# A differential-attention layer: one weighted sum of each segment made later, a shorter polynomial on VectorE, gates folded into two weights

## The edit

1. From unit 7 to unit 13 of a segment with VectorE's block the sums run one unit further behind: TensorE makes none in unit 7 and two in unit 14.
2. VectorE's polynomial has another form, with one operation fewer for the block. `share_rest` is cut in two functions, called one after the other.
3. The chain that normalizes a segment loses two operations; `subln` and `1 - LAMBDA_INIT` move into the output weights.
4. Both gates are multiplied into copies of the weights, `wo_gated` and `wf_gated`, once a batch; an output step's evacuation is one operation, not two.
5. The layer norm of the next chunk and its load move to earlier units in some bodies.
6. `shared` can return 2 (a second block for VectorE), if a sum of positive numbers is at most -1. That never holds, so the count stays at one block in 109 segments, and the code for a second block isn't reached.

```diff
+    D_UNIT, D_BEHIND, D_SECOND, D_LINKS = 6, 14, (10, 13), 5
+        return 2 if sum(light.get(step, 4) for step in steps) <= -1 and not normed else 1
+    def sums_at(body, u):
+        def over(v):
+            return v - LAG - (v >= 0 and shared(body * SEGS + v // NB) > 0 and MORE[0] <= v % NB < MORE[1])
+        return range(over(u - 1) + 1, over(u) + 1)
+
+    MORE = (D_UNIT + 1, 14)
...
                         for n in (PAIRS * u, PAIRS * u + 1):
                             scores(body, u, n)
-                        if u >= LAG:
-                            weighted(body, sums[u - LAG])
-                        elif gp > 0:
-                            weighted(body - 1, sums_before[u - LAG])
...
+                        for at in sums_at(body, u):
+                            if at >= 0:
+                                weighted(body, sums[at])
+                            elif gp > 0:
+                                weighted(body - 1, sums_before[at])
...
-                link.then(V.tensor_tensor(e_tmp[:, :, :], two, e_gate[:, gate:gate + 1, :].broadcast_to([P, 2, E]), ALU.mult))
-                V.tensor_tensor(dst[:, n0:n0 + 2, :], e_tmp[:, :, :], base[:, n0:n0 + 2, :], ALU.add).then_inc(e_evacuated, 1)
+                V.tensor_tensor(dst[:, n0:n0 + 2, :], two, base[:, n0:n0 + 2, :], ALU.add).then_inc(e_evacuated, 1)
...
+            def gate_weights(b):
+                if b == 0:
+                    dve.wait_ge(subln_loaded, NH // 2 * DMA)
+                    V.tensor_scalar(subln_sb[:, :], subln_sb[:, :], 1.0 - LAMBDA_INIT, None, ALU.mult).then_inc(subln_scaled, 1)
+                    dve.wait_ge(subln_scaled, 1)
+                dve.wait_ge(e_mod_loaded, (b + 1) * 2 * EC * DMA)
+                V.scalar_tensor_tensor(wo_gated[:, :, :], wo[:, :, :], subln_sb[:, 0:1], wo_gated[:, :, :], ALU.mult, ALU.mult)
+                V.tensor_tensor(wf_gated[:, :, :], wf[:, :, :], wf_gated[:, :, :], ALU.mult).then_inc(e_gated, 1)
...
-                link.then(V.tensor_tensor(d_y[:, :], d_y[:, :], d_n, ALU.subtract))
...
-                link.then(V.scalar_tensor_tensor(d_out, d_y[:, :], POLY[4], d_y[:, :], ALU.add, ALU.mult))
-                for i in (3, 2, 1):
-                    link.then(V.scalar_tensor_tensor(d_out, d_out, POLY[i], d_y[:, :], ALU.add, ALU.mult))
-                V.scalar_tensor_tensor(d_out, d_out, POLY[0], d_n, ALU.add, ALU.mult).then_inc(d_done, 1)
...
+                link.then(V.scalar_tensor_tensor(d_y[:, :], d_n, SHIFT, y, ALU.subtract, ALU.subtract))
...
+                link.then(V.scalar_tensor_tensor(out, d_y[:, :], -POLY[0], d_y[:, :], ALU.add, ALU.mult))
...
+                link.then(V.scalar_tensor_tensor(out, out, POLY[1], out, ALU.add, ALU.mult))
+                link.then(V.scalar_tensor_tensor(out, out, POLY[2], d_y[:, :], ALU.add, ALU.mult))
+                V.scalar_tensor_tensor(out, out, -POLY[3], d_n, ALU.add, ALU.mult).then_inc(d_done, 1)
...
-                link.then(V.tensor_scalar(seg_rc[:, :], seg_r[:, :], coef[:, 0:1], None, ALU.mult))
-                link.then(V.tensor_tensor(seg_w[:, :, :], seg_t[:, :, 0:VD], seg_rc[:, :].rearrange("p (c o) -> p c o", o=1).broadcast_to([P, NQ, VD]), ALU.mult))
+                link.then(V.scalar_tensor_tensor(seg_w[:, :, :], seg_t[:, :, 0:VD], coef[:, 0:1],
+                                                 seg_r[:, :].rearrange("p (c o) -> p c o", o=1).broadcast_to([P, NQ, VD]), ALU.mult, ALU.mult))
```

More of the change, by code:

```diff
@@ L13 @@
 P = 128
-POLY = [0.7355579137802124, 2.0393989086151123, 2.827145576477051, 2.613037347793579, 1.8219317197799683]
+POLY = [-2.135305643081665, 4.020981311798096, 4.626499652862549, -0.9490653276443481]
+SHIFT = 1.2185084819793701
 LEAD = 1.3595123291015625
-BIAS = (126.0 + LEAD) / 4.0
+BIAS = (126.0 + LEAD) / 4.0 - 64.0
 ROUND = 1.5 * 2.0 ** 21
@@ L119, in adaln_diff_attention, with norm_at @@
     E_LATE = [[2 * NG // 2 + 2 + 8 * tc + d for d in (0, 1, 3, 4, 5, 6)] for tc in range(NC - 1)]
+    def norm_at(body):
+        return (3 * NB + 14 if body < GP - 1 else BODY - 4)
     def outputs(p):
@@ L155, in steps_of @@
         return at
-    S_LINKS, E_LINKS, P_LINKS = 7, 6, 4
-    D_UNIT, D_BEHIND, D_LINKS = 6, 14, 6
+    S_LINKS, E_LINKS, P_LINKS = 6, 2, 4
+    D_UNIT, D_BEHIND, D_SECOND, D_LINKS = 6, 14, (10, 13), 5
     ALL_SEGS = B * GP * SEGS
@@ L166, in shared, with blocks_of @@
         turn = gp == GP - 1 and b < B - 1
-        return k % (GP * SEGS) > 0 and not (turn and seg >= 3)
+        if k % (GP * SEGS) == 0 or (turn and seg >= 3):
+            return 0
+        light = {("a", 0): 1, ("a", 1): 1, ("a", 6): 2, ("a", 7): 2, ("e", 0): 2, ("e", 2): 1, ("e", 3): 1, ("e", 4): 2, ("e", 5): 2}
+        steps = {step[0:3:2] for u, step in steps_of(k // SEGS).items() if u // NB == seg}
+        normed = norm_at(k // SEGS) // NB == seg and k // SEGS + 1 < (B - 1) * GP
+        return 2 if sum(light.get(step, 4) for step in steps) <= -1 and not normed else 1
+    def blocks_of(k):
+        first = (k * NB + D_UNIT) * PAIRS
+        return [first, first + PAIRS + 1][0:shared(k)]
     SHARES = [sum(shared(j) for j in range(k)) for k in range(ALL_SEGS + 1)]
@@ L172, in shared_unit, with merged_unit @@
         return shared(unit // NB) and unit % NB == D_UNIT
+    def merged_unit(unit):
+        return shared(unit // NB) > 1 and unit % NB == D_UNIT + 1
     def shared_block(n):
-        return n >= 0 and shared_unit(n // PAIRS) and n % PAIRS == 0
+        return n >= 0 and n in blocks_of(n // (PAIRS * NB))
     def shares_below(n):
@@ L180, in shares_below @@
             return 0
-        k, at = divmod(n, PAIRS * NB)
-        return SHARES[k] + (shared(k) and at > PAIRS * D_UNIT)
+        k = n // (PAIRS * NB)
+        return SHARES[k] + sum(m < n for m in (blocks_of(k) if k < ALL_SEGS else ()))
     def exps_below(n):
@@ L194, in sums_of @@
         if shared(k):
-            units.insert(units.index(D_BEHIND) + 1, D_UNIT)
+            units.insert(units.index(D_BEHIND + (shared(k) > 1)) + 1, D_UNIT)
         return units
@@ L264, in adaln_diff_attention @@
         coef = sb("coef", [P, 1])
-        subln_sb = sb("subln_sb", [2 * 32, VD])
+        subln_sb = sb("subln_sb", [P, 1])
         keys = [sb(f"keys{i}", [P, PAIRS, T], BF16) for i in range(2)]
@@ L273, in adaln_diff_attention @@
         seg_r = sb("seg_r", [P, CH // 32])
-        seg_rc = sb("seg_rc", [P, CH // 32])
         seg_w = sb("seg_w", [P, CH // 32, VD])
@@ L281, in adaln_diff_attention @@
         seg_rs = sb("seg_rs", [64, CH // 32])
-        seg_n = sb("seg_n", [64, CH // 32, VD])
         seg_a = sb("seg_a", [32, CH // 32, 2 * VD])
@@ L308, in adaln_diff_attention @@
         e_x = sb("e_x", [P, BPC, E])
-        e_gate = sb("e_gate", [P, 2, E])
+        wo_gated, wf_gated = (sb(f"w_{n}_gated", [P, EC, E]) for n in ("o", "f"))
         e_open_t = sb("e_open_t", [P, 1])
-        e_tmp = sb("e_tmp", [P, 2, E])
         e_x2 = sb("e_x2", [P, BPC, E])
@@ L341, in adaln_diff_attention @@
         p_x = (a_x, e_x)
-        p_rest = (a_rest[:, :], e_tmp[:, :, :].rearrange("p n e -> p (n e)"))
+        p_rest = (a_rest[:, :], wo_gated[:, :, :].rearrange("p c e -> p (c e)"))
         p_parts = (a_parts, probs[:, 0:2, :, :, :].rearrange("p u r h c -> p (u r h c)").bitcast(BF16)[:, 0:4 * PARTS * CH].rearrange("p (i k t) -> p i k t", i=4, k=PARTS))
@@ L363, in tail_bank, with probs_of, exps_of @@
             return aux if tc < NC - 1 else (pv, aux)[i % 2]
-        def probs_of(unit):
-            return d_probs if shared_unit(unit) else probs[:, RING_AT[unit] % PRING, :, :, :]
+        def probs_of(unit, pair):
+            return d_probs[:, pair, :, :] if shared_unit(unit) else probs[:, RING_AT[unit] % PRING, pair, :, :]
+        def exps_of(n):
+            unit, pair = n // PAIRS, n % PAIRS
+            return probs_of(unit + 1 if shared_unit(unit) and merged_unit(unit + 1) else unit, pair)
         sp_passed, pool_passed, pe_passed, dve_passed = (sem(f"{e}_passed") for e in ("sp", "pool", "pe", "dve"))
@@ L417, in adaln_diff_attention @@
         e_mod_loaded = sem("e_mod_loaded")
+        subln_loaded = sem("subln_loaded")
+        subln_scaled = sem("subln_scaled")
+        e_gated = sem("e_gated")
         e_product = sem("e_product")
@@ L510, in e_modulation @@
             def e_modulation(b):
-                for i in range(2):
-                    sp.dma_start(e_gate[:, i, :], mod_scr[bass.ds(b, 1), i, :].broadcast_to([P, E])).then_inc(e_mod_loaded, DMA)
+                if b > 0:
+                    sp.wait_ge(e_evacuated, b * (NC * E_STEPS))
+                for i, w in enumerate((wo_gated, wf_gated)):
+                    for c in range(EC):
+                        sp.dma_start(w[:, c, :], mod_scr[bass.ds(b, 1), i, :].broadcast_to([P, E])).then_inc(e_mod_loaded, DMA)
             def e_store(b, tc, evacuated):
@@ L571, in _ @@
```

(121 more changed lines are left out.)

## The computation

```python
# x: [4, 2048, 256], 16 heads of two halves of 8 features
mod = silu(c) @ wmod                       # sa, ca, ga, sb, cb, gb, per batch
ga, gb = sign * max(|.|, 0.25)             # the gates
h = layernorm(x) * (1 + ca) + sa
q, k, v = h @ Wq.T, h @ Wk.T, h @ Wv.T     # 32 half heads for q and k, 16 heads of 16 for v
aw = softmax(q * 8**-0.5 @ k.T)            # 2048 x 2048 for each batch and half head
aw = aw[:, :, 0] - lam * aw[:, :, 1]
attn = aw @ v
attn = rmsnorm(attn) * subln_w * (1 - LAMBDA_INIT)
x = x + ga * (attn @ Wo.T)
h = layernorm(x) * (1 + cb) + sb
x = x + gb * (h @ (ternary(Wf) * scale).T)
```

## Where the time went without the edit

| | |
|---|---|
| median of three runs | 3791.56 us (3791.15 to 3792.26) |
| profiled execution | 3791.86 us, span 3790.1 us |
| ScalarE (ACT) busy | 3707.0 us, 98% |
| TensorE (PE) busy | 3664.0 us, 97% |
| VectorE (DVE) busy | 2217.3 us, 59% |
| GpSimd (POOL) busy | 624.6 us, 16% |
| chain that ended last | ACT 55%, PE 29%, issue 13%, DVE 1% |
| granted TensorE clock, 120 to 3760 us | 1.00 |

### Profiler output for the unedited kernel

One profiled execution on the slowest core, in us unless ns is written; L12 is line 12 of the kernel. 1 busy time (PEld: TensorE's weight loads), 2 busy tenths in 40 slices (PEclk: granted clock), 3 DMA queues, 4 the chain that ended last, 5 costly groups with the idle time before them and its releaser, 6 DMA issues.

```text
span 3790.1 us, 76222 instructions
## 1 busy us (share of the span) xinstructions
PE 3664.0 (97%) x32110; PEld 932.0 (25%) x32110; DVE 2217.3 (59%) x3710; ACT 3707.0 (98%) x4075; POOL 624.6 (16%) x402
## 2 busy tenths in 40 slices
PE   7999999999999999999999999999999999999997
PEld 5222222122222222222222222222222222212222
DVE  7455666563266666666346666656534655655665
ACT  5999999999999999999999999999999999999996
POOL 5211212112121211212112121121201101101101
PEclk9999999999999999999999999999999999999999
DMA  7221121112212221121221312221114110300000
GB/s 260 55 51 35 39 55 37 42 35 67 45 38 48 60 54 43 47 53 55 47 54 44 67 37 45 49 68 43 48 36 85 43 43 14 62 5 14 21 20 24
DMA packets 132412, 188.21 MB, mean 50 GB/s; under 512 B 11120, under 2 KB 107168, under 8 KB 132056
## 3 DMA queue, kind: packets, MB, share of 16 engines
q1 hardware_dynamic: 131240, 182.39, 19.4%
q10 hardware_dynamic: 816, 0.79, 0.1%
HBM read 97.54 MB, written 85.40 MB: 48 GB/s over the span
## 4 chain that ended last, share of the span: by engine, by line
ACT 55%; PE 29%; issue 13%; DVE 1%; SPq 0%; POOL 0%; DMA 0%; DVEq 0%; POOLq 0%; ACTq 0%
ACT probs L893 53%; PE ps L1015 15%; PE ps L998 9%; PE ps L920 2%; ACT wmod_sb L893 2%; PE ps L928 1%; DVE seg_t L1341 1%; PE ps L914 1%; SPq L478 0%; PE ps L978 0%; DMA wmod_sb<-in_wmod_dram 0%; PE ps L965 0%; POOL a_rest L768 0%; POOL probs L775 0%; POOL e_tmp L768 0%
## 5 line engine op out<-in xcount | busy, mean ns | idle before, releaser
L893 ACT ACTIVATE probs<-ps 128x1024 f32<-128x1024 f32 x3878 | 3567.7, 1192 | 7.8 <-PE ps L998 7.3
L1015 PE MATMUL ps<-probs,values 128*32 128x512 f32 x14552 | 1939.2, 605 | 5.9 <-DVE seg_t L1341 1.9
L998 PE MATMUL ps<-queries,keys 51*128 51x512 bf16 x7680 | 1296.4, 385 | 76.2 <-DMA queries<-wmod_sb 6.1
L810 POOL TENSOR_TENSOR seg_rs<-seg_ms,neg_half 64x16 f32<-64x16 f32 x128 | 370.2, 2893 | 2350.1 <-DVE seg_ms L1350 2350.1
L998 PEld LDWEIGHTS ps<-queries,keys 51*128 51x128 bf16 x7680 | 323.9, 93 | 1585.2 <-ACT probs L893 1424.3
L1341 DVE STREAM_TRANSPOSE seg_t<-ps 128x512 f32<-128x512 f32 x128 | 91.8, 717 | 928.4 <-PE ps L1015 928.4
L1015 PEld LDWEIGHTS ps<-probs,values 128*32 128x32 f32 x14552 | 286.3, 108 | 556.7 <-issue 464.7
L1329 DVE SCALAR_TENSOR_TENSOR wmod_sb<-wmod_sb,d_y 128x1024 f32<-128x1024 f32 x327 | 400.6, 1225 | 11.2
L1315 DVE TENSOR_SCALAR d_y<-ps 128x1024 f32<-128x1024 f32 x109 | 133.5, 1225 | 129.8 <-PE ps L998 129.8
L893 ACT ACTIVATE wmod_sb<-ps 128x1024 f32<-128x1024 f32 x109 | 140.0, 1284 | 0.0
L1330 DVE SCALAR_TENSOR_TENSOR wmod_sb<-wmod_sb,gates 128x1024 f32<-128x1024 f32 x109 | 133.6, 1225 | 3.7
(11 more groups left out here) (164 smaller groups left out, 1938.9 us busy)
## 6 DMA issues: line engine op xcount, KB each, us to landing
queries<-q_scr SPq DMA_DIRECT2D x58, 384.0 KB
keys<-k_scr SPq DMA_DIRECT2D x58, 384.0 KB
v_scr<-a_v SPq DMA_DIRECT2D x16, 1024.0 KB, 4.5
values<-v_scr SPq DMA_DIRECT2D x29, 512.0 KB
k_scr<-a_parts SPq DMA_DIRECT2D x28, 384.0 KB, 2.6
q_scr<-a_parts SPq DMA_DIRECT2D x28, 384.0 KB, 2.6
e_x<-in_x_dram SPq DMA_DIRECT2D x18, 512.0 KB, 6.6
out_dram<-e_y SPq DMA_DIRECT2D x16, 512.0 KB, 3.0
```

The costliest lines, as they stand in the source:

```text
L810: nc.gpsimd.tensor_tensor(seg_rs[:, :], seg_ms[:, :], neg_half[0:64, :], ALU.pow).then_inc(seg_rs_done, 1)
L893: nc.scalar.activation(probs_of(unit)[:, n % PAIRS, :, :], slots[slot_of(body, n)], ACT.Exp).then_inc(exp_done, 1)
L998: last = nc.tensor.matmul(slots[slot_of(body, n)][:, half, :], keys[buf][at:at + KS_ROWS, n % PAIRS, blk * P:(blk + 1) * P], queries[buf][ ...
L1015: last = nc.tensor.matmul(pv[j:j + VW, :], values[buf][:, blk, half, :], probs_of(unit)[:, pair, half, :], start=(blk == 0), stop=(blk == ...
```

## Timing with the edit

Change in run time: +0.73%.

The change makes the kernel slower: 3819.76 us, median of four runs (3818.88 to 3820.37), against 3791.91 us (3791.15 to 3792.42) for the kernel before. The ratio is 1.0073, 95% interval 1.0056 to 1.0091, so 27.9 us more. The forecast was 3850 us (3798 to 3882): the right side, twice the size.

The account below looks back on a forecast made before the run. The prediction took ScalarE's about 3,990 exponentials to pace the kernel, with TensorE nearly as full. Full and lighter segments gave +65 us, the kernel's end -3 us; less a little absorbed, it expected 3850 us, range 3798 to 3882.

Parts of the forecast that it names:

- the missing sum makes TensorE wait for a slot: After unit 7's missing sum, TensorE's second extra score block waits for an exponential, 0.85 us idle; full segments keep some 0.7 us.
- the sum left out isn't the one that holds up the next scores: Behind VectorE's block: unit 6's sum delays the scores and stays; the one left out comes a unit later.
- 0.7 us for each of about 70 full segments: Segments full of pieces: TensorE had only about 0.4 us of waiting to give back, so some 0.7 us each is lost.
- The idle wait: TensorE finishes a score block at 3.8 and waits until about 4.65 for the exponential started at 1503.44: 0.85 us.
- 0.4 us for each of 40 lighter segments: Lighter segments: a loss of 0.4 us each, counted with the full segments in the +65 us.
- The working ahead of the sum: Unit 14, segments without pieces: 2.7 us of exponentials against two sums and a slot wait, ScalarE starving about 0.3 us.
- A gap of 0.3 us behind VectorE's block: ScalarE behind VectorE's block: starts 1.20 us apart against about 0.91 us at full rate, so 0.3 us lost.
- the strongest way to the other side: Scores run ahead, closing 0.3 us in all 109 segments, about 3757 us; faster by over 0.2% had chance 0.12.
- The shorter polynomial and chain off the path: VectorE's shorter polynomial and chain were said to be off the path, so not to count in the time.
- The 3 us behind the last sum: Behind the last sum, some four gate products of 0.69 us no longer needed: -3 us.
- the lost gate products: Gate products of 0.69 us each on VectorE, removed; only some four behind the last sum count, -3 us.

## Review

### Why the prediction had the side right and the size wrong

The main cause of the 27.9 us is the order of TensorE's sums; nothing else in the change costs time. With only this order put into the old kernel (no sum in the unit behind VectorE's block, two sums seven units later) it took 3823.5 us against 3792.28 us; with only the old order put back into the changed kernel, 3792.27 us.

- **That the missing sum makes TensorE wait for a slot, and that this time is lost where TensorE is full: right.** Scores have three PSUM slots. Without a sum between, TensorE fills them and waits for the exponential, 0.69 us of idle TensorE in a full segment of the trace. In a segment full of projection pieces (eight of them in the 16 units) its work is about 28 us of 28.5, so what it waits more it can't catch up. The Trainium skill says, in "PSUM — Partial Sum Buffer", section "Engine vs sequencer instructions", that "MATMULs start and complete in program order"; the trace agrees: the sum that had its inputs stood behind the blocked scores, and began at 1516.75, 0.32 us after these had started at 1516.43. With the sum left out in unit 13 and not in 7, where TensorE's waits in a full segment are 0.73 us and not 1.14, the kernel took 3803.74 us; with the sum left out in unit 7 as in the change, but made up in unit 11 and not in 14, 3822.94 us.
- **That the sum left out isn't the one that holds up the next scores: right.** The sum made in unit 6 still stands ahead of them, and the exponential of unit 7's first block came no earlier: its ends lost 14.4 us over the whole kernel, and 8.7 us before.
- **0.7 us for each of about 70 full segments, 49 us: the term that was mis-sized.** It measured 21.9 us: 45 of the 127 segments compared grew by more than 0.4 us, by 0.49 us in the mean. The number of them is the larger part of the miss (25 fewer at 0.7 us are 17.5 us), the size of each the rest (45 at 0.21 us too much are about 9.5 us). The idle wait was taken as 0.85 us, from an exponential of 1.2 us; the one that held the slot took 1.03 us, as its record did not overlap the one ahead, and the wait was 0.69 us (with it the two pairs of blocks took 0.76 us more than two unhindered ones). TensorE's waits for slots before were 0.54 us, not 0.4, and two sums back to back saved 0.14 us. In one full segment followed through the traces that gives 0.46 us, where it grew by 0.45 us (28.53 to 28.98 us).
- **0.4 us for each of 40 lighter segments: wrong.** The working ahead of the sum had 0.3 us for segments without pieces. Such a segment grew by 0.02 us (28.49 to 28.51). The prediction counted each late start of ScalarE as lost. But a fed ScalarE starts an exponential before the last one ends, by more with each one (up to some 0.4 us), and a start that comes later first uses up this lead; what counts is the end, every 0.917 us. Behind the two sums one start came 0.21 us late in a segment without pieces, and its end 0.02 us late; in a full segment, where it came 0.48 us late, its end was 0.28 us late. The part-filled segments grew by 0.1 to 0.3 us. With the sum made up in unit 11 a segment without pieces took 28.51 us as well. All segments but the 45 brought 7.7 us, where 16 us was forecast.
- **A gap of 0.3 us behind VectorE's block: mis-read in the same way.** It was taken from starts, which were said to give the rate of the exponentials; behind a late start they don't. The starts are 1.20 us apart (1502.24 to 1503.44), the ends 0.99 us (1503.47 to 1504.46), 0.08 us over 0.917. So the strongest way to the other side, to close it in 109 segments, had 8 us to win and not 30.
- **The shorter polynomial and chain off the path: right.** VectorE was busy 251 us less, and with the old order of sums the kernel was as fast as before (ratio 0.9996, interval 0.9987 to 1.0006). The 3 us behind the last sum stand in the profiled execution of the change (31.4 against 34.4 us behind the last segment's transpose), and the three other kernels that have the rest of the change, with other orders of sums, take 31.5 to 32.6 us there; the old kernel with the new order takes 35.3 us. That the lost gate products make this difference wasn't tested alone. In the medians the rest of the change was worth 3.7 us with the new order of sums (3819.76 against 3823.5 us) and nothing with the old one (3792.27 against 3792.28 us), so its worth is open within about 4 us.

### What to carry to other kernels

Where two engines are both nearly full and hand blocks over through few slots, taking other work out from between two blocks doesn't put the producer ahead: it meets a ring of full slots, and its wait is lost for good if its work fills the period. Move work so that the gap falls where the producer is behind, and judge each stage by itself: the same order cost 0.45 us in a full segment and 0.02 us in one with room. To find lost time of an engine whose records overlap, take the distances of ends, not of starts and not the idle time.

### What the runs showed of the hardware

ScalarE's exponentials of 128x1024 from PSUM start 0.903 us apart and end 0.917 us apart when fed, so its records grow from 1.02 us behind a gap to nearly 1.4 us, and then about 0.3 us of lateness is free. More exactly, the end is late by about what the start is late beyond the part of the record ahead that exceeds 1.02 us: behind a record of 1.35 us a start 0.42 us late cost 0.08 us, behind one of 1.21 us a start 0.48 us late cost 0.28 us, and one 0.21 us late cost 0.02 us. The timeline of ScalarE before, in a segment without pieces, shows the first of these:

```profile
528.14 1.35 ACT L893 ACTIVATE wmod_sb<-ps 128x1024 f32<-128x1024 f32 x1
529.46 3.78 ACT L893 ACTIVATE probs<-ps 128x1024 f32<-128x1024 f32 x4
```

The start at 529.46 comes 1.32 us after the one before, and its end, at 530.48, 0.99 us after 529.49. The Trainium skill, "ScalarE: Activation LUTs", section "What ACT_TABLE_LOAD costs", gives 186 ns plus 0.833 ns an element for an ACTIVATE with immediate scale and bias, and an overlap of about 93 ns: an estimate from that page is 1.04 us alone and 0.95 us in a row. The traces have 1.02 and 0.917 us, and the overlap of records isn't a constant.

A weighted sum of eight matmuls (128x512, f32) takes 1.00 us until the next instruction of TensorE when scores follow and 0.88 us when a piece follows; two of them back to back take 1.86 us.
